# VectorE's order in the expert part: two gated chunks ahead of the last inversion, and a chunk's weighting ahead of the next product

## The chip, the core and the metric

The kernel runs on one core of one Trainium2 chip. The metric is the device time of one execution in microseconds (us), as the median over several executions. TensorE (PE in the rows) multiplies matrices, ScalarE (ACT) applies functions, VectorE (DVE) does elementwise work and reductions, GpSimd (POOL) does elementwise work beside it, and SyncE (SP) issues DMA transfers. Each engine takes its instructions in the order of its own program; between engines they are tied by semaphores only.

## The reference

The input has two batches of 512 tokens with 128 features. A cross attention with 16 heads of 64 reads a context of 154 rows beside the tokens themselves, and its output is added to the input. Then comes a gated mixture of 16 experts plus one shared expert, and this is where the change lies:

```
x = x + xattn(ctx, layernorm(x))            # 16 heads, softmax over 154 + 512 keys
n = layernorm(x)
comb = gate weights of the 4 best experts of 16 (sigmoid scores, 2 of 4 groups)
h = silu(n @ w1[e]) * (n @ w3[e])           # 64 wide, for every expert e
x = x + sum_e comb[:, e] * (h @ w2[e]) + shared expert
```

All of it is in float32.

## The kernel before

**Attention.** The heads are taken in pairs, 8 pairs for each batch, so there are 16 units (numbers 0 to 15). A unit's softmax is left undivided; its row sums go into a bank of PSUM by a product with a matrix of ones (L1007 and L1011 for the last unit, `last_denominators`). VectorE then inverts them in `invert`: a 32x32 transpose of the bank (L629), a reciprocal of one column of each block (L631) and a broadcast transpose back (L633). `norm_out` multiplies the unit's values by the inverse (L640), TensorE projects the result by `wo` (`project_out`, L1018), and VectorE adds that to the running sum (`add_out`, L663).

**Expert part.** The experts are taken two at a time, which gives 8 chunks of 128 hidden rows for each batch, and a ninth, 64 rows, for the shared expert. `CHUNKS` lists the 18 chunks: g = 0 to 7 are batch 0's, 8 and 9 are the shared expert's of batch 0 and of batch 1, and 10 to 17 are batch 1's. For each g:

- `up(g)` on TensorE (L910 to L912): two products of three matmuls each, into one half of two PSUM banks, left and right by turns.
- `silu(g)` on ScalarE (L522).
- `hidden(g)` on VectorE. For batch 0 it is two steps: the second product times the rows of gate weights, into PSUM (L801), and that times the silu, into `hT` (L805). For batch 1, whose gate weights aren't known yet, it is one step, silu times the second product (L792), kept in the tiles `SUM`, `w1s` and `w3s`; `weighted(g)` multiplies the kept tile by the rows of gate weights later (L813).
- `down(g)` on TensorE (L923): adds the chunk to the batch's sum. A matmul with float32 operands shows as two.

`up(g)` waits until `hidden(g - 2)` has read the bank that it writes to (the semaphore `h_part`) and `silu(g - 2)` too.

**Gate weights.** They come back from the gate as a small tile (`combT`), go out to memory (`comb_rows`, L278), and SyncE reads them back as rows that are spread over 64 partitions each, two transfers for each of the 8 chunks (L282), into the tiles `PR` that held the exponentials. Each chunk has a semaphore, `cb_loaded[c]`.

**The order around the change.** Each engine's order is written out by hand. On TensorE, the last unit ends with `up(0)`, the turn of the gate weights, the product of values, `up(1)`, `last_denominators`. Then g runs from 2 to 17: `up(g)`, then `down(g - 2)` for g up to 11. Behind `up(2)` and `down(0)` stands `project_out(15)`; `down(0)` waits for `on_done` of the last unit, since its bank held that unit's values. From g = 15 on, `up(g)` is followed by `down(g - 5)`, and `down(13)` to `down(17)` stand at the end. Before the first of VectorE's `hidden` stand the gate's small steps and `add_out(14)`.

VectorE's loop over g before the change:

```
        invert(UNITS - 1)
        for g in range(len(CHUNKS)):
            hidden(g)

            if g == 1:
                norm_out(UNITS - 1)
...
            elif g >= WEIGH_AT:
                weighted(g - WEIGH_AT + NCH + 1)
        for g in range(len(CHUNKS) - WEIGH_AT + NCH + 1, len(CHUNKS)):
            weighted(g)
        result(1)
```

`WEIGH_AT` is 14 and `NCH` is 9, so the step at g weights chunk g - 4.

Of the kernel before, what the change touches and what calls it, by code (L numbers as in the profile page):

```python
# [19 lines left out]
UNITS = B * PAIRS  # L20
# [19 lines left out]
NCH = CH + 1  # L40
# [4 lines left out]
WEIGH_AT = 14  # L45


def build(nc, ctx, xt, xT, cx, mask, maskT, lngb, wqkv, wo, gate_w, gate_b, w1, w3, w2, ws2, ident, sel, own, out):
# [127 lines left out]
    def up_bank(g, k):  # L176

        return (left, right)[g % 2][k]
# [3 lines left out]
    def routed(g):  # L182

        return g - sum(c == CH for _, c in CHUNKS[:g])

    def kept(g):

        b, c = CHUNKS[g]
        return b == 1 and c < CH
# [3 lines left out]
    def h_tile(g):  # L193

        return h_kept[CHUNKS[g][1]] if kept(g) else hT[g % 3][:, :]

    def den_bank(u):

        return psS[0][:, 0:512] if isinstance(u, int) and u == UNITS - 1 else right[1]

    def value_bank(u):

        return psS[1][:, 0:512] if isinstance(u, int) and u == UNITS - 1 else left[1]
# [335 lines left out]
    def _(dve):  # L539
# [86 lines left out]
        def invert(u):  # L626

            dve.wait_ge(den_done, u + 1)
            nc.vector.transpose(dturn[:, :], den_bank(u)).then_inc(den_turned, 1)  # L629
            dve.wait_ge(den_turned, u + 1)  # L630
            nc.vector.reciprocal(dinv[:, :], dturn[:, :].rearrange("p (j a) -> p j a", a=32)[:, :, 0]).then_inc(den_inv, 1)  # L631
            dve.wait_ge(den_inv, u + 1)
            nc.vector.transpose(rden[:, :].rearrange("p (j a) -> p j a", a=32),  # L633
                                dinv[:, :].unsqueeze(2).broadcast_to([P, S // 32, 32])).then_inc(rden_done, 1)

        def norm_out(u):

            dve.wait_ge(rden_done, u + 1)
            dve.wait_ge(pv_done, u + 1)
            nc.vector.tensor_tensor(on[:, :], value_bank(u), rden[:, :], ALU.mult).then_inc(on_done, 1)  # L640
# [19 lines left out]
        def add_out(u, b):  # L660

            dve.wait_ge(wo_done, u + 1)
            nc.vector.tensor_tensor(acc[:, b, :], acc[:, b, :], out_bank(u), ALU.add).then_inc(acc_done, 1)  # L663
# [22 lines left out]
        def token_stats(b):  # L686

            dve.wait_ge(x2_turned, b + 1)
            stats_of(b, turned_tiles(b)).then_inc(x2_stats, 1)
# [4 lines left out]
        def token_norm(b):  # L694
            dve.wait_ge(x2_sd, b + 1)
            linked(nc.vector.reciprocal(sd[:, b, 0:QT], sd[:, b, 0:QT]))
            for src, rows, k in turned_tiles(b):
                last = nc.vector.tensor_scalar(x2n[:, k, :], src, mv[:, b, k, 0:1], sd[:, b, k:k + 1],
                                               ALU.subtract, ALU.mult)
            last.then_inc(x2_normed, 1)  # L700
# [24 lines left out]
        def gate_groups(b):  # L725

            dve.wait_ge(scores_done, b + 1)

            linked(nc.vector.tensor_scalar(sc[:, :, :], sc[:, :, :], 1.0, None, ALU.add))
            linked(nc.vector.reciprocal(sc[:, :, :], sc[:, :, :]))  # L730
            linked(nc.vector.tensor_tensor(sm_[:, :, :], sc[:, :, :], gbias[:, :].unsqueeze(1).broadcast_to([P, QT, E_N]),
                                           ALU.add))
            sg = sm_[:, :, :].rearrange("p t (g e) -> p t g e", g=GROUPS)
            linked(nc.vector.tensor_reduce(gmx[:, :, :], sg, AX.X, ALU.max))
            other = gmx[:, :, :].unsqueeze(2).broadcast_to([P, QT, GROUPS, GROUPS])
            mine = gmx[:, :, :].unsqueeze(3).broadcast_to([P, QT, GROUPS, GROUPS])
            nc.vector.tensor_tensor(cmp_g[:, :, :, :], other, mine, ALU.is_gt)
            linked(nc.vector.tensor_tensor(eq_g[:, :, :, :], other, mine, ALU.is_equal))

            low = low4[:, :, :].unsqueeze(1).broadcast_to([P, QT, GROUPS, GROUPS])  # L740
            linked(nc.vector.tensor_tensor(eq_g[:, :, :, :], eq_g[:, :, :, :], low, ALU.mult))
            linked(nc.vector.tensor_tensor(cmp_g[:, :, :, :], cmp_g[:, :, :, :], eq_g[:, :, :, :], ALU.add))
            linked(nc.vector.tensor_reduce(keep[:, :, :], cmp_g[:, :, :, :], AX.X, ALU.add))
            linked(nc.vector.tensor_scalar(keep[:, :, :], keep[:, :, :], float(TOPK_GROUPS), None, ALU.is_lt))
            kb = keep[:, :, :].unsqueeze(3).broadcast_to([P, QT, GROUPS, GE])
            linked(nc.vector.tensor_tensor(sg, sg, kb, ALU.mult))
            linked(nc.vector.tensor_scalar(keep[:, :, :], keep[:, :, :], -1.0, BIG, ALU.add, ALU.mult))
            linked(nc.vector.tensor_tensor(sg, sg, kb, ALU.add))
# [20 lines left out]
        def tokens_low(b):  # L769

            dve.wait_ge(x2_high, b + 1)
            nc.vector.tensor_tensor(x2_lo[:, b, :], x2T[:, b, :], x2_hi[:, b, :].bitcast(F32), ALU.subtract)\
                .then_inc(x2_low, 1)

        def hidden(g):
            b, c = CHUNKS[g]
            rows = P if c < CH else INTER
            if g >= 3 and not kept(g):

                dve.wait_ge(y_done, g - 2)  # L780
            h3 = up_bank(g, 1)[0:rows, :]
            h = h_tile(g)[0:rows, :]
            if c == CH:

                dve.wait_ge(sil_done, g + 1)
                nc.vector.tensor_tensor(h, sil[g % 2][0:rows, :], h3, ALU.mult).then_inc(h_done, 1)
                return

            if kept(g):

                dve.wait_ge(sil_done, g + 1)
                nc.vector.tensor_tensor(h, sil[g % 2][:, :], h3, ALU.mult).then_inc(h_part, 1)  # L792
                return

            dve.wait_ge(up_done, g + 1)
            dve.wait_ge(cb_loaded[c], 32 * (b + 1))
            dve.wait_ge(exp_done, UNITS * STU)
            if g > 0:

                dve.wait_ge(h_done, g)  # L800
            nc.vector.tensor_tensor(psS[0][:, 512:1024], h3, cb[b][:, c, :], ALU.mult).then_inc(h_part, 1)  # L801
            dve.wait_ge(h_part, routed(g) + 1)

            dve.wait_ge(sil_done, g + 1)
            nc.vector.tensor_tensor(h, sil[g % 2][:, :], psS[0][:, 512:1024], ALU.mult).then_inc(h_done, 1)  # L805

        def weighted(g):

            b, c = CHUNKS[g]
            h = h_tile(g)  # L810
            dve.wait_ge(h_part, routed(g) + 1)
            dve.wait_ge(cb_loaded[c], 32 * (b + 1))
            nc.vector.tensor_tensor(h, h, cb[b][:, c, :], ALU.mult).then_inc(h_done, 1)  # L813

        def result(b):
            dve.wait_ge(y_done, (b + 1) * NCH)
            nc.vector.tensor_tensor(acc[:, b, :], acc[:, b, :], sum_bank(b), ALU.add).then_inc(res_done, 1)
# [8 lines left out]
        gate_groups(0)  # L826
        gate_experts()
        add_out(UNITS - 2, 1)
        invert(UNITS - 1)
        for g in range(len(CHUNKS)):  # L830
            hidden(g)

            if g == 1:
                norm_out(UNITS - 1)
            elif g == 2:
                add_out(UNITS - 1, 1)
            elif g == 3:
                token_stats(1)
            elif g == 4:
                token_norm(1)  # L840
            elif g == 6:
                tokens_low(1)
            elif g == 7:
                gate_groups(1)
            elif g == 8:
                gate_experts()
            elif g == 12:
                result(0)
            elif g >= WEIGH_AT:
                weighted(g - WEIGH_AT + NCH + 1)  # L850
        for g in range(len(CHUNKS) - WEIGH_AT + NCH + 1, len(CHUNKS)):
            weighted(g)
        result(1)
# [399 lines left out]
```

## Time and profile before

| | |
|---|---|
| median of 3 runs | 377.0 us (376.2 to 381.16) |
| profiled execution, its own time | 377.92 us |
| profiled execution, span | 376.2 us |
| instructions in the span | 5741 |
| expert part in the trace, from `up(0)` to the end of the span | 312.01 to 376.2 us |

The span is the time from the first to the last instruction of the profiled execution; its own time also holds what lies around the span, here 1.7 us. In the rows, a line of the timeline gives an instruction's start and duration in us, and in brackets how long its engine sat idle before it and what ended that.

### The profile page before, as it was taken

The page shows a single profiled execution, that of the slowest core. Times are in us where ns is not written, and L with a number is a line of the kernel's source. Part 1 is how long each engine was busy: PE and PEld are TensorE (multiplying, and loading weights), DVE is VectorE, ACT ScalarE, POOL GpSimd, SP SyncE. Part 2 cuts the span into 40 slices and gives each one's busy share as a digit, 9 for nine tenths or more (in the row PEclk, how much of TensorE's full clock was granted, in tenths as well). Part 3 has the DMA queues.
Part 4 walks back from the last instruction along what each step waited for, and adds up shares of the span by engine and source line. Part 5 has one row for each costly group of instructions (what it writes and reads, how often), then busy time and mean ns, then how long its engine had stood idle before and what let it go on. Part 6 is the DMA issues. An engine that isn't in the chain of part 4 may idle for free.

```text
span 376.2 us, 5741 instructions
## 1 busy us (share of the span) xinstructions
PE 351.3 (93%) x2105; PEld 212.9 (57%) x2105; DVE 257.5 (68%) x440; ACT 177.5 (47%) x224; POOL 214.0 (57%) x126
## 2 busy tenths in 40 slices
PE   0689999999999999999999999999999999799995
PEld 0367574747474747474747465656565554366551
DVE  5877885848484848484849494857576763578564
ACT  2247573727272727272737273636354654047320
POOL 3355979876676758584949494949493906100000
PEclk9999999999999999999999999999999999899999
DMA  6510000000000000000000000000000001500061
GB/s 174 174 34 16 7 16 14 17 28 2 28 2 28 2 28 5 24 9 21 9 21 12 19 16 14 16 14 14 2 14 2 7 2 50 186 2 0 32 205 49
DMA packets 13696, 12.32 MB, mean 33 GB/s; under 512 B 2260, under 2 KB 10952, under 8 KB 13672
## 3 DMA queue, kind: packets, MB, share of 16 engines
q1 hardware_dynamic: 13384, 11.92, 10.3%
q8 instruction: 17, 0.28, 0.3%
q10 hardware_dynamic: 288, 0.07, 0.1%
q14 instruction: 7, 0.06, 0.0%
HBM read 11.39 MB, written 0.59 MB: 32 GB/s over the span
## 4 chain that ended last, share of the span: by engine, by line
PE 82%; DVE 6%; ACT 5%; SPq 2%; DMA 2%; issue 1%; DVEq 0%
PE psS L979 21%; PE psX L989 21%; PE psX L953 6%; PE psS L946 6%; ACT PR L419 5%; PE psX L999 4%; PE psX L1018 3%; PE psS L923 3%; SPq L282 2%; PE psS L928 2%; PE psX L967 2%; DVE nm L649 2%; PE psX L910 1%; PE psS L989 1%; PE psX L912 1%
## 5 line engine op out<-in xcount | busy, mean ns | idle before, releaser
L353 POOL TENSOR_TENSOR SUM<-SUM,PR 128x1024 f32<-128x1024 f32 x62 | 147.2, 2374 | 5.8
L649 DVE TENSOR_REDUCE nm<-psX 128x2 f32<-128x672 f32 x128 | 104.6, 853 | 17.0 <-PE psX L953 15.8
L348 POOL TENSOR_TENSOR SUM<-PR 128x1024 f32<-128x1024 f32 x16 | 38.4, 2399 | 83.4 <-ACT PR L419 71.2
L989 PE MATMUL psX<-PR,V 128*64 128x512 f32 x360 | 83.2, 596 | 0.0
L419 ACT ACTIVATE PR<-psS,kbias 128x1024 f32<-128x1024 f32 x32 | 33.9, 1113 | 93.0 <-PE psS L979 92.9
L419 ACT ACTIVATE PR<-psS 128x1024 f32<-128x1024 f32 x64 | 65.5, 1027 | 12.5 <-PE psS L979 11.5
L629 DVE STREAM_TRANSPOSE dturn<-psX 128x512 f32<-128x512 f32 x15 | 10.8, 717 | 62.8 <-PE psX L999 62.8
L989 PEld LDWEIGHTS psX<-PR,V 128*64 128x64 f32 x360 | 24.6, 137 | 45.2 <-issue 45.2
L953 PE MATMUL psX<-KH,QH 64*128 64x336 f32 x256 | 41.5, 358 | 2.3 <-ACT KH L408 0.9
L979 PE MATMUL psS<-QH,KH 64*128 64x512 f32 x192 | 40.1, 413 | 2.2 <-ACT PR L419 0.2
L953 PEld LDWEIGHTS psX<-KH,QH 64*128 64x128 f32 x256 | 24.2, 186 | 27.0 <-issue 13.7
L979 PE MATMUL psS<-QR,KR 64*128 64x512 f32 x192 | 38.2, 391 | 0.0
L979 PE MATMUL psS<-QH,KL 64*128 64x512 f32 x192 | 38.1, 390 | 0.0
L979 PE MATMUL psS<-QL,KH 64*128 64x512 f32 x192 | 38.0, 390 | 0.0
L658 DVE TENSOR_TENSOR nmw<-nm 128x8 f32<-128x8 f32 x16 | 27.3, 1707 | 0.6
L522 ACT ACTIVATE sil<-psX 128x512 f32<-128x512 f32 (+1 forms) x18 | 10.7, 597 | 31.7 <-PE psX L912 31.7
L946 PE MATMUL psS<-wv,kvT 128*128 128x128 f32 x192 | 25.4, 285 | 0.0
L946 PEld LDWEIGHTS psS<-wv,kvT 128*128 128x128 f32 x192 | 24.6, 200 | 0.8 <-issue 0.8
L979 PEld LDWEIGHTS psS<-QH,KH 64*128 64x128 f32 x192 | 18.2, 184 | 10.5 <-ACT PR L419 8.1
L910 PE MATMUL psX<-x_hi,w_hi 128*128 128x512 f32 (+1 forms) x36 | 19.0, 527 | 2.8 <-DVE psS L801 2.5
L979 PEld LDWEIGHTS psS<-QR,KR 64*128 64x128 f32 x192 | 18.3, 184 | 4.0
L979 PEld LDWEIGHTS psS<-QH,KL 64*128 64x128 f32 x192 | 18.2, 184 | 4.0
(183 smaller groups left out, 483.5 us busy)
## 6 DMA issues: line engine op xcount, KB each, us to landing
PR<-comb_rows SPq DMA_DIRECT2D x32, 128.0 KB, 2.9
wqk<-in_wqkv SPq DMA_DIRECT2D x16, 128.0 KB, 2.0
wv<-in_wqkv SPq DMA_DIRECT2D x16, 64.0 KB, 1.8
wop<-in_wo SPq DMA_DIRECT2D x16, 64.0 KB, 1.7
w1s<-in_w SPq DMA_DIRECT2D x1, 544.0 KB, 5.1
w3s<-in_w SPq DMA_DIRECT2D x1, 544.0 KB, 7.8
x_tok<-in_xt SPq DMA_DIRECT2D x2, 256.0 KB, 3.5
acc<-in_xT SPq DMA_DIRECT2D x1, 512.0 KB, 8.4
```

What stands on the lines that cost most here:

```text
L348: nc.gpsimd.tensor_tensor(s[:, :, :], pr[:, 0], pr[:, 1], ALU.add).then_inc(sum_step if tiles > 2 else sum_done, 1)
L353: nc.gpsimd.tensor_tensor(s[:, :, :], s[:, :, :], pr[:, t], ALU.add)\
L419: nc.scalar.activation(PR[par][:, n, :, :].rearrange("p h s -> p (h s)"), psS[n % 2][:, :], ACT.Exp, scale=SCALE, **bias)\
L649: nc.vector.tensor_reduce(nm2[:, n // 2, n % 2, :], psX[n % 2][:, :].rearrange("p (h n) -> p h n", h=2)[:, :, 0:HALF], AX.X, ALU.max, nega ...
L658: nc.vector.tensor_tensor(nmw[:, :, :, 0], nm2[:, :, 0, :], nm2[:, :, 1, :], ALU.min).then_inc(joined, 1)
L910: nc.tensor.matmul(dst, w13_hi[:, k, cols], x2_hi[:, b, :], start=True, stop=False)
L923: nc.tensor.matmul(sum_bank(b), w2s[0:rows, c, :], h_tile(g)[0:rows, :], start=first, stop=last)\
L946: last = nc.tensor.matmul(psS[1][:, P * t:P * t + P], kvT[:, b, at:at + P], wv[:, :], start=True, stop=True)
L953: last = nc.tensor.matmul(psX[n % 2][:, 512 * h:512 * h + HALF], QH[par][r, P * t:P * t + P], KH[par][r, HALF * a:HALF * a + HALF], start= ...
L979: last = nc.tensor.matmul(psS[n % 2][:, 512 * h:512 * h + S], k[r, :], q[r, :], start=j == 0, stop=j == len(parts) - 1)
L989: last = nc.tensor.matmul(value_bank(u)[cols, :], V[par][:, j, cols], PR[par][:, j, h, :], start=j == 0, stop=j == KT - 1)
L999: last = nc.tensor.matmul(den_bank(u)[DH * h:DH * h + DH, :], ones[:, :], SUM[par][:, h, :], start=True, stop=True)
```

## The change

Two things are moved in VectorE's loop. `invert(15)` goes from ahead of the loop to behind `hidden(1)`, so VectorE takes the products of chunks 0 and 1 first. And for g from 14 to 17, `weighted(g - 4)` stands ahead of `hidden(g)` instead of behind it. No instruction is added or taken away, and no other engine's order changes.

```diff
--- before.py
+++ after.py
@@ -826,11 +826,13 @@
         gate_groups(0)
         gate_experts()
         add_out(UNITS - 2, 1)
-        invert(UNITS - 1)
         for g in range(len(CHUNKS)):
+            if g >= WEIGH_AT:
+                weighted(g - WEIGH_AT + NCH + 1)
             hidden(g)
 
             if g == 1:
+                invert(UNITS - 1)
                 norm_out(UNITS - 1)
             elif g == 2:
                 add_out(UNITS - 1, 1)
@@ -846,8 +848,6 @@
                 gate_experts()
             elif g == 12:
                 result(0)
-            elif g >= WEIGH_AT:
-                weighted(g - WEIGH_AT + NCH + 1)
         for g in range(len(CHUNKS) - WEIGH_AT + NCH + 1, len(CHUNKS)):
             weighted(g)
         result(1)
```

On VectorE, at the passage from attention to the expert part: the row sums' bank is `psS`, `dturn`, `dinv` and `rden` are the steps of `invert(15)`, `hT` the hidden tile of a chunk of batch 0, and `on` the normalised output of the last unit.

```order
+L801 TENSOR_TENSOR psS<-psX,PR 128x512
+L805 TENSOR_TENSOR hT<-sil,psS 128x512
+L801 TENSOR_TENSOR psS<-psX,PR 128x512
+L805 TENSOR_TENSOR hT<-sil,psS 128x512
 L629 STREAM_TRANSPOSE dturn<-psS 128x512
 L631 RECIPROCAL dinv<-dturn 128x16
 L633 STREAM_TRANSPOSE rden<-dinv 128x512
-L801 TENSOR_TENSOR psS<-psX,PR 128x512
-L805 TENSOR_TENSOR hT<-sil,psS 128x512
-L801 TENSOR_TENSOR psS<-psX,PR 128x512
-L805 TENSOR_TENSOR hT<-sil,psS 128x512
 L640 TENSOR_TENSOR on<-psS,rden 128x512
```

The four steps of chunks 0 and 1 have moved from behind the three steps of the inversion to ahead of them; `norm_out` stays behind both.

On VectorE, at g = 14 and 15: L792 is `hidden` (kept in `SUM` for g = 13, in `w1s` for g = 14 and 15), L813 is `weighted`.

```order
 L817 TENSOR_TENSOR acc<-acc,psS 128x512
 L792 TENSOR_TENSOR SUM<-sil,psX 128x512
+L813 TENSOR_TENSOR SUM<-SUM,PR 128x512
 L792 TENSOR_TENSOR w1s<-sil,psX 128x512
 L813 TENSOR_TENSOR SUM<-SUM,PR 128x512
```

The weighting of chunk 10 now stands ahead of the product of chunk 14; that of chunk 11, which comes next, was behind the product of chunk 15 and is now ahead of it.

On VectorE, at the end: the product of chunk 17 goes into `w3s`, and the `L813` rows on `w1s` and `w3s` weight chunks 14 to 17.

```order
 L813 TENSOR_TENSOR SUM<-SUM,PR 128x512
 L792 TENSOR_TENSOR w3s<-sil,psX 128x512
-L813 TENSOR_TENSOR SUM<-SUM,PR 128x512
 L813 TENSOR_TENSOR w1s<-w1s,PR 128x512 x2
 L813 TENSOR_TENSOR w3s<-w3s,PR 128x512 x2
```

The weighting of chunk 13 no longer stands between the product of chunk 17 and the last four weightings.

## Rows read from the trace of the kernel before

**Rows 1.** Page, part 1: busy time and share of the span.

```profile
PE 351.3 (93%) x2105; PEld 212.9 (57%) x2105; DVE 257.5 (68%) x440; ACT 177.5 (47%) x224; POOL 214.0 (57%) x126
```

**Rows 2.** Timeline, 316 to 330 us: start, duration, engine, line, [idle before].

```profile
316.63 10.27 SPq L282 DMA_DIRECT2D PR<-comb_rows  x16
...
321.33 0.60 ACT L522 ACTIVATE sil<-psX 128x512 f32<-128x512 f32 x1 [4.40 <-PE psX L912]
...
322.99 1.03 PE L1011 MATMUL psS<-SUM,ones 128*64 128x512 f32 x4
...
324.06 0.72 DVE L629 STREAM_TRANSPOSE dturn<-psS 128x512 f32<-128x512 f32 x1 [9.90 <-PE psS L1011]
...
325.10 0.71 DVE L633 STREAM_TRANSPOSE rden<-dinv 128x512 f32<-128x512 f32 x1
...
325.74 0.67 DVE L801 TENSOR_TENSOR psS<-psX,PR 128x512 f32<-128x512 f32 x1
...
326.55 0.76 PE L910 MATMUL psX<-x_hi,w_hi 128*128 128x512 f32 x1 [2.54 <-DVE psS L801]
...
327.26 0.70 DVE L801 TENSOR_TENSOR psS<-psX,PR 128x512 f32<-128x512 f32 x1
...
328.60 0.68 DVE L640 TENSOR_TENSOR on<-psS,rden 128x512 f32<-128x512 f32 x1
...
329.43 1.26 PE L923 MATMUL psS<-hT,w2s 128*128 128x512 f32 x2
```

**Rows 3.** The rows' tile `PR`, 312 to 377 us: issue to landing of all 32 transfers.

```profile
DMA to landing us min/median/max: 2.7/2.9/4.0
```

**Rows 4.** Chain that ended last, in order of time: start, duration, what.

```profile
330.69 0.86 PE psS L1018 x2
...
335.63 0.86 PE psS L923 x2
...
337.89 0.86 PE psS L923 x2
...
364.13 3.40 DMA PR<-comb_rows
```

**Rows 5.** Timeline, 354 to 374 us.

```profile
354.69 10.04 SPq L282 DMA_DIRECT2D PR<-comb_rows  x16
...
358.59 0.69 DVE L792 TENSOR_TENSOR SUM<-sil,psX 128x512 f32<-128x512 f32 x1
...
360.32 0.69 DVE L792 TENSOR_TENSOR w1s<-sil,psX 128x512 f32<-128x512 f32 x1 [1.05 <-ACT sil L522]
...
360.93 0.68 DVE L813 TENSOR_TENSOR SUM<-SUM,PR 128x512 f32<-128x512 f32 x1
...
361.67 1.13 PE L923 MATMUL psS<-SUM,w2s 128*128 128x512 f32 x2 [0.61 <-DVE SUM L813]
...
367.10 0.69 DVE L792 TENSOR_TENSOR w3s<-sil,psX 128x512 f32<-128x512 f32 x1 [0.96 <-ACT sil L522]
...
367.70 0.68 DVE L813 TENSOR_TENSOR SUM<-SUM,PR 128x512 f32<-128x512 f32 x1
...
368.31 1.29 DVE L813 TENSOR_TENSOR w1s<-w1s,PR 128x512 f32<-128x512 f32 x2
...
368.44 1.13 PE L923 MATMUL psS<-SUM,w2s 128*128 128x512 f32 x2 [1.12 <-DVE SUM L813]
...
373.04 0.69 DVE acc L817
```

**Rows 6.** Windows: stretch, length; busy PE, PEld, DVE, ACT, POOL; granted clock; DMA share, GB/s.

```profile
326.00:327.00 1.00, 0.45 (x1) 0.48 (x2) 0.97 (x2) 0.00 (x0) 0.00 (x0) 0.68 0.58 195
...
327.00:328.00 1.00, 1.00 (x4) 0.71 (x4) 0.83 (x3) 0.00 (x0) 0.00 (x0) 0.50 0.65 154
...
329.00:330.00 1.00, 1.00 (x3) 0.46 (x2) 0.80 (x2) 0.51 (x1) 0.00 (x0) 0.61 0.00 0
...
367.00:368.00 1.00, 0.32 (x1) 0.00 (x0) 0.90 (x2) 0.07 (x1) 0.00 (x0) 1.00 0.31 115
```

## The prediction

> **What bounds the kernel now.** I read the page's first part, then the chain of work that ended last, then the timeline of the two places that the diff touches, and the windows for the clock there. TensorE is busy 351.3 of 376.2 us [rows 1], so a change in VectorE's order is worth only what it takes out of TensorE's few pauses. In the stretch of the change there are three that VectorE ends. The first is the longest: TensorE finishes the row sums at 322.99 + 1.03 = 324.02 and starts `up(2)` at 326.55, after 2.54 us idle, released by L801 [rows 2]. The others are 0.61 us ahead of the L923 at 361.67 and 1.12 us ahead of the L923 at 368.44, both released by L813 [rows 5].
>
> The first pause costs twice. The granted clock is 0.68 in the microsecond from 326, 0.50 in the next (that from 328 reads the same) and 0.61 in that from 329 [rows 6]: half of the two levels, 1.2 instead of 2.4 GHz, after the idle stretch. `up(2)` then takes from 326.55 to the L923 at 329.43 [rows 2], 2.88 us. At the full clock six such matmuls and one `down` take 337.89 - 335.63 = 2.26 us, of which `down` is 0.86 [rows 4], so `up` is 1.40.
>
> Why does VectorE release so late? It sits idle 9.90 us until the row sums are there at 324.06, and the inversion stands in front of everything [rows 2]. Chunk 0's and 1's products wait behind it although their inputs are ready: the silu of chunk 1 starts at 321.33 and lasts 0.60, and the gate weights' rows are read back from 316.63 on, 16 issues in 10.27 us, 0.64 each [rows 2]. Chunk 0 needs the first two, chunk 1 the next two, which begin at 316.63 + 3 x 0.64 = 318.55 at the latest. With the 2.9 us of a median landing, chunk 1's rows are there at 321.5, with the longest, 4.0 us, at 322.55 [rows 3].
>
> **Part one: the products go ahead of the inversion.** Two products of two steps each, 0.70 us a step in a chain [rows 2], are 2.8 us of VectorE. Chunk 0's go into the idle stretch from 320 on. Chunk 1's start when its silu and rows are there, at 321.9 to 322.6, and end 1.4 us later, between 323.3 and 324.0. The row sums end at 324.02, so the inversion starts at 324.06 as before. The cover is the 9.90 us idle; if the rows came later than 322.6, every further microsecond would delay the inversion by one, and with it `norm_out`, `down(0)` and `project_out(15)`.
>
> What that gives on TensorE: `up(2)` needs the bank read by the product of chunk 0, long done, so it starts right behind the row sums, at 324.05, and at the full clock ends at 325.45. Then `down(0)` waits for `norm_out`, and that is what is late next. L633 ends at 325.10 + 0.71 = 325.81, L640 starts some 0.05 later and takes 0.68 [rows 2], so it ends at 326.54, and TensorE goes on 0.06 later (as it does at 361.67 behind the L813 of 360.93 + 0.68 [rows 5]), at 326.60. It stands 1.15 us instead of 2.54 + whatever the clock takes. `down(0)` and `project_out(15)` are 0.86 each plus 0.1 for a start from rest, so `up(3)` begins at 328.4. Before it begins at 330.69 + 0.86 = 331.55 [rows 4]. **The gain there is 3.1 us:** 2.7 from the four VectorE steps that no longer lie between the inversion and `norm_out`, the rest from the clock.
>
> Everything behind is then 3.1 us earlier. `turn(1)`, the gate of batch 1, its weights and their transfers follow from `up(3)` and `add_out(15)` by semaphores only. The one thing with its own time is the transfer of batch 0's rows, whose last landing (316.63 + 10.27 + at most 4.0, about 331) is far ahead of chunk 7. So I count it whole.
>
> **Part two: a weighting ahead of the product.** `weighted(10)` waits for batch 1's rows of chunk 0, and `hidden(14)` to `hidden(17)` are now queued behind such waits. Times in this part are those of the trace of before; the shift of 3.1 applies to all of them. The rows' issues begin at 354.69, 16 in 10.04 us [rows 5], so those of chunk 0 both land by 355.3 + 2.9 = 358.2, at the longest by 359.3. VectorE is through with the product of chunk 13 at 358.59 + 0.69 = 359.28 and then idles 1.05 us until the silu for chunk 14 is there at 360.32 [rows 5]. A step of 0.68 fits in that gap, so `hidden(14)` isn't delayed, and the product that TensorE waits for, 0.61 us, is ready long before.
>
> The same holds for the rest: the rows' pace of 1.26 us a chunk is faster than TensorE's `up` and `down`, which take 2.26. Ahead of the product of chunk 17 VectorE idles 0.96 us [rows 5]; the weighting of chunk 13 takes 0.60 of it (367.10 to 367.70 is the pace of steps that don't depend on each other) [rows 5].
>
> At the end, TensorE has five `down` to do from 368.44 to 373.04, 0.92 each [rows 5]. Before, the weighting of chunk 13 is the first thing behind the product of chunk 17, and `down(13)` starts with it. After the change that of chunk 14 stands in this place, while `down(13)` has already run in the pause. Four instead of five remain: 0.92 us less. VectorE's pace, 0.6 a step, stays ahead of TensorE's. **The gain is 0.61 + 0.92, with 0.1 for a start from rest that falls away at the first pause: 1.6 us.** Bounds: 0.6 if only the first pause closes, 1.9 if every pause released by L813 goes and the L923 start warm.
>
> **The sum.** 3.1 + 1.6 = 4.7. The profiled execution has a span of 376.2 us and 1.7 around it, 377.92 in all, 0.9 above the median of 377.0. Its span would become 371.5, its time 373.2, and by the median the prediction is 377.0 - 4.7 = **372.3 us**.
>
> **The rivals.**
>
> *The clock falls all the same.* A pause of 1.15 us between `up(2)` and `down(0)` stays. If it brings the lower clock, what the windows from 326 to 330 show is lost again: 1 - granted clock, 0.32 + 0.50 + 0.50 + 0.39 = 1.7 us of full-clock work [rows 6]. The time would be 374.0. Against it: the pause of 1.12 us ahead of 368.44 leaves the clock at 1.00 in the microsecond in which it lies [rows 6], and in the first place the clock still reads 0.68 for a microsecond that began almost 2 us after TensorE stopped. The Trainium skill (TensorE: Matmul & The Clock Gate, section "A second HAM failure mode: psum-queue depth-cycling") tells of a kernel in which frequent short pauses between groups of matmuls are enough to swing the clock between its levels; by that rule the sum would be 3.0 instead of 4.7. No pause of this length in the rows here shows it. I give it 0.11.
>
> *VectorE stands in front of rows that are late.* This is the one that ends slower. The first place costs from landings of 4.0 us on, and its gain is gone at 4.0 + 2.7 = 6.7; `hidden(14)` is held up from 359.28 + 0.36 - 355.3, so 4.3 us on. At landings of 8 us, twice the longest, the first place would lose 1.3 and the second hold `hidden(14)` by 3.7, of which some 2.4 were already lost before, when `down(10)` waited for the same rows: 377 + 1.3 + 1.3, about 379.6. Against it: 32 transfers landed in 2.7 to 4.0 us [rows 3], beside the same work. 0.02.
>
> *The first place gives all, the second nothing,* or the reverse: TensorE's pause at 368.44 would remain if `up(17)` came so much earlier that VectorE's idle stretch ahead of chunk 17 closes. 377.0 - 3.1 - 0.6 = 373.3; if, the other way, something between `up(3)` and the weights' return keeps its old time, 377.0 - 1.6 = 375.4. Nothing in the rows holds it. 0.08 together.
>
> *The change doesn't do what it says,* that is, `up(2)` still waits, since the row sums and not the products were what it needed: 377.0. The releaser is L801, so 0.02.
>
> **How the numbers follow.** The forecast, 372.3 with bounds 371.4 to 373.6, has 0.77. Two runs of before lie 0.8 us apart, so a median can be off by that much. The range goes from 370.6 to 375.3 and takes in the clock's case and the second place's loss. A change under 2% (7.5 us, about what a measurement of this kernel can tell from no change) is what every case but the late rows comes to, and those only beyond the price worked out here: faster by more than 2% would need 369.5, 0.04; slower by more than 2%, 0.02; within, 0.94.
>
> **What would show it.** In the profile after: L801 and L805 twice ahead of L629, with L629 still at about 324 and 0 to 2 us idle ahead of it instead of 9.90; L910 right behind L1011; the clock at 1.00 from 326 to 330; L923 at about 326.6; the span's end near 371.5. At the end, L813 ahead of each L792, no pause ahead of `down(10)`, and `down(13)` running before the product of chunk 17 is weighted. A clock under 1.00 between 326 and 330, or an L629 later than 324.5, would make the first sum wrong; an L792 that waits for L282's transfers, the second.

## The result, and the profile after

The changed kernel takes 372.72 us (median of 4 runs, 371.27 to 374.22), the kernel before 376.69 (4 runs, 376.2 to 381.16). The medians lie 4.0 us apart. The ratio of the two, put together from all executions, is 0.9881, with a 95% interval of 0.985 to 0.9913, which is 4.5 us of 376.69; 4.7 were forecast. The profiled execution took 371.98 us, of which 370.2 are the span.

The two spans lie 6.0 us apart, more than the change is worth, since the profiled execution after reached the inversion 1.3 us earlier, at a place that the change doesn't touch (the last section tells where that comes from). So I measure from L629, the first step of `invert(15)`, to the last L817, the result of batch 1, and split that at the second L458, the copy of batch 1's gate weights. The timeline after, around the inversion, answers to [rows 2]:

```profile
319.06 0.70 DVE L801 TENSOR_TENSOR psS<-psX,PR 128x512 f32<-128x512 f32 x1 [6.20 <-issue]
...
320.03 0.60 ACT L522 ACTIVATE sil<-psX 128x512 f32<-128x512 f32 x1 [4.40 <-PE psX L912]
...
320.61 0.70 DVE L801 TENSOR_TENSOR psS<-psX,PR 128x512 f32<-128x512 f32 x1
...
321.35 0.69 DVE L805 TENSOR_TENSOR hT<-sil,psS 128x512 f32<-128x512 f32 x1
...
321.69 1.03 PE L1011 MATMUL psS<-SUM,ones 128*64 128x512 f32 x4
...
322.65 0.50 PE L910 MATMUL psX<-x_hi,w_hi 128*128 128x512 f32 x1
...
322.76 0.72 DVE L629 STREAM_TRANSPOSE dturn<-psS 128x512 f32<-128x512 f32 x1 [0.73 <-PE psS L1011]
...
324.55 0.69 DVE L640 TENSOR_TENSOR on<-psS,rden 128x512 f32<-128x512 f32 x1
...
325.39 1.10 PE L923 MATMUL psS<-hT,w2s 128*128 128x512 f32 x2 [1.09 <-DVE on L640]
...
326.32 1.02 PE L1018 MATMUL psS<-on,wop 128*128 128x512 f32 x2
```

All that was to be seen in [rows 2] has turned round. VectorE has done both products before L629 (the last L805 starts at 321.35), and idles 0.73 us instead of 9.90 ahead of the inversion. TensorE goes on with `up(2)` at 322.65, while the last of the row sums' matmuls, started at 321.69, ends. `down(0)` now waits 1.09 us for L640 alone. In the windows that answer to [rows 6] the granted clock (the last number but two) stays at 1.00 through that pause:

```profile
325.00:326.00 1.00, 0.61 (x2) 0.40 (x3) 0.97 (x3) 0.00 (x0) 0.00 (x0) 1.00 0.52 180
326.00:327.00 1.00, 1.00 (x5) 0.47 (x3) 0.57 (x1) 0.00 (x0) 0.00 (x0) 1.00 0.52 186
327.00:328.00 1.00, 1.00 (x5) 0.69 (x4) 0.62 (x1) 0.00 (x0) 0.00 (x0) 1.00 0.16 61
```

`project_out(15)` starts to stream at 326.49 and takes 0.86 in the chain that ended last, so `up(3)` begins at 327.35, 4.59 us behind L629. Before it was 331.55 - 324.06 = 7.49 [rows 2, 4].

```profile
326.49 0.86 PE psS L1018 x2
```

The end, which answers to [rows 5]:

```profile
354.39 0.69 DVE L792 TENSOR_TENSOR SUM<-sil,psX 128x512 f32<-128x512 f32 x1
...
355.00 0.69 DVE L813 TENSOR_TENSOR SUM<-SUM,PR 128x512 f32<-128x512 f32 x1
...
356.12 0.69 DVE L792 TENSOR_TENSOR w1s<-sil,psX 128x512 f32<-128x512 f32 x1 [0.44 <-ACT sil L522]
...
356.70 1.02 PE L923 MATMUL psS<-SUM,w2s 128*128 128x512 f32 x2
...
361.20 1.88 PE L923 MATMUL psS<-SUM,w2s 128*128 128x512 f32 x4
...
362.03 0.69 DVE L792 TENSOR_TENSOR w3s<-sil,psX 128x512 f32<-128x512 f32 x1 [0.96 <-ACT sil L522]
...
363.38 1.98 PE L923 MATMUL psS<-w1s,w2s 128*128 128x512 f32 x4 [0.29 <-DVE w1s L813]
...
367.11 0.69 DVE L817 TENSOR_TENSOR acc<-acc,psS 128x512 f32<-128x512 f32 x1 [1.99 <-PE psS L923]
```

The weighting of chunk 10 (355.00) stands in the gap ahead of the product of chunk 14, and that still waits for its silu alone, now 0.44 us. L923 at 356.70 has no pause ahead of it. At 361.20 `down(12)` and `down(13)` run in one piece, and the product of chunk 17 comes on VectorE only behind their start, at 362.03. A pause of 0.29 us is left, ahead of `down(14)`. The transfers of the gate weights' rows landed in the same time as in [rows 3]:

```profile
DMA to landing us min/median/max: 2.7/3.0/3.7
```

From L629 to the result it is 367.11 - 322.76 = 44.35 us, before 373.04 - 324.06 = 48.98. **4.63 us less: 2.90 up to the copy of the gate weights, 1.73 behind it.**

### The profile page after: what moved, and what is told of

It reads as the page before. It is cut to its first block, busy times and chain, and to the rows that moved or that the text cites. A ratio compares the mean times of both kernels' runs of the same rounds, so it can differ in the third digit from the quotient of the medians.

```text
span 370.2 us, 5741 instructions
## 1 busy us (share of the span) xinstructions
PE 347.7 (94%) x2105; PEld 210.6 (57%) x2105; DVE 257.5 (70%) x440; ACT 177.5 (48%) x224; POOL 214.0 (58%) x126
## 4 chain that ended last, share of the span: by engine, by line
PE 85%; DVE 6%; ACT 6%; issue 1%; DMA 1%; POOL 1%; DVEq 0%
PE psS L979 22%; PE psX L989 21%; PE psX L953 6%; PE psS L946 5%; ACT PR L419 5%; PE psX L999 4%; PE psX L1018 4%; PE psS L923 3%; PE psX L910 2%; PE psS L928 2%; PE psX L912 2%; PE psX L911 2%; PE psX L967 2%; PE psS L989 1%; PE psS L930 1%; PE psS L929 1%
## 5 line engine op out<-in xcount | busy, mean ns | idle before, releaser
L629 DVE STREAM_TRANSPOSE dturn<-psX 128x512 f32<-128x512 f32 x15 | 10.8, 717 | 62.7 <-PE psX L999 62.7
L946 PE MATMUL psS<-wv,kvT 128*128 128x128 f32 x192 | 24.1, 275 | 0.0
L946 PEld LDWEIGHTS psS<-wv,kvT 128*128 128x128 f32 x192 | 23.4, 191 | 0.7 <-issue 0.7
L910 PE MATMUL psX<-x_hi,w_hi 128*128 128x512 f32 (+1 forms) x36 | 18.5, 514 | 0.2
```

The costliest lines, as they stand in the source:

```text
L910: nc.tensor.matmul(dst, w13_hi[:, k, cols], x2_hi[:, b, :], start=True, stop=False)
L946: last = nc.tensor.matmul(psS[1][:, P * t:P * t + P], kvT[:, b, at:at + P], wv[:, :], start=True, stop=True)
```

## The experiments

Two theories were set against each other at each part. Mine: two gains that don't depend on each other, the first from VectorE's four steps that left the path between inversion and `norm_out`, the second from weightings that fit in VectorE's gaps. The rivals: that the low clock was most of the first loss; that `up(2)` alone or `norm_out` alone matters; that the products queued behind the rows' waits cost something. No kernel leaves out a part of the computation; e3 adds products that nothing reads.

The times of all runs, with three stamps of each profile (us; L458 is the copy of batch 1's weights, L817 the last result) and the two stretches between them. The first two rows are the four executions each of the result; the ratios of e1 to e4 are to 19 further executions of the kernel before (median 376.69), those of e5, e7 and e8 to 17 (376.45), those of e9 to e12 to 23 (376.54). Stamps and stretches come from one profiled execution each:

| run | median (runs) | ratio, 95% interval | L629 | L458 | L817 | first stretch | second stretch |
|---|---|---|---|---|---|---|---|
| before | 376.69 (4) | | 324.06 | 352.49 | 373.04 | 28.43 | 20.55 |
| the change | 372.72 (4) | 0.9881, 0.985 to 0.9913 | 322.76 | 348.29 | 367.11 | 25.53 | 18.82 |
| e1 products first | 374.35 (6) | 0.9946, 0.9924 to 0.9967 | 322.44 | 347.96 | 368.52 | 25.52 | 20.56 |
| e2 weightings first | 374.51 (9) | 0.9935, 0.9901 to 0.9969 | 324.97 | 355.66 | 374.49 | 30.69 | 18.83 |
| e3 clock kept | 377.5 (12) | 1.0009, 0.9989 to 1.0028 | 322.67 | 350.94 | 371.49 | 28.27 | 20.55 |
| e4 chunk 0 first | 374.37 (6) | 0.993, 0.991 to 0.9951 | 324.06 | 350.77 | 369.59 | 26.71 | 18.82 |
| e5 `norm_out` first | 378.49 (10) | 1.0033, 1.0001 to 1.0064 | 324.04 | 354.41 | 374.96 | 30.37 | 20.55 |
| e6 = e2 again | 374.56 (1) | | 322.50 | 350.74 | 369.60 | 28.24 | 18.86 |
| e7 = the change | 371.82 (5) | 0.9866, 0.9845 to 0.9886 | 322.77 | 348.28 | 367.10 | 25.51 | 18.82 |
| e8 `up(3)` ahead | 371.6 (6) | 0.9847, 0.9823 to 0.987 | 324.19 | 348.54 | 366.80 | 24.35 | 18.26 |
| e9 rows late | 376.14 (10) | 0.998, 0.9956 to 1.0003 | 323.77 | 349.29 | 371.86 | 25.52 | 22.57 |
| e10 rows late, products first | 376.23 (10) | 0.9976, 0.9944 to 1.0008 | 324.01 | 349.53 | 373.45 | 25.52 | 23.92 |
| e11 = e8 again | 370.73 (6) | 0.9836, 0.9811 to 0.9862 | 323.89 | 348.24 | 366.53 | 24.35 | 18.29 |
| e12 = the change | 372.53 (6) | 0.9892, 0.9866 to 0.9917 | 322.24 | 347.77 | 366.58 | 25.53 | 18.81 |

**One part at a time (e1, e2, e6).** e1 is the changed kernel with the weightings put back:

```diff
         for g in range(len(CHUNKS)):
-            if g >= WEIGH_AT:
-                weighted(g - WEIGH_AT + NCH + 1)
             hidden(g)
...
+            elif g >= WEIGH_AT:
+                weighted(g - WEIGH_AT + NCH + 1)
```

> The products of chunks 0 and 1 stand ahead of the last inversion; the weightings stand behind the products, as before. My theory (two independent gains): 2.9 us less than before, 373.8 at a median of 376.7, ratio 0.992; the pauses of 0.6 and 1.1 us ahead of L923, released by L813, are still there at the end. Rival (the first gain is given back later, or the second pauses close by themselves): 0 or over 4 us less.

Its first stretch is that of the change (25.52), its second that of before (20.56): 46.08 in all, 2.90 less than before. By the times it is 2.0 less (ratio 0.9946; the interval reaches to 2.9): its six executions fall in two groups, 373.4 to 373.8 and 374.9 to 375.0, which the last section takes up. The pauses of [rows 5] are back to the hundredth:

```profile
357.15 1.12 PE L923 MATMUL psS<-SUM,w2s 128*128 128x512 f32 x2 [0.61 <-DVE SUM L813]
...
363.92 1.12 PE L923 MATMUL psS<-SUM,w2s 128*128 128x512 f32 x2 [1.12 <-DVE SUM L813]
```

e2 is the changed kernel with the inversion put back:

```diff
+        invert(UNITS - 1)
         for g in range(len(CHUNKS)):
...
             if g == 1:
-                invert(UNITS - 1)
                 norm_out(UNITS - 1)
```

> The weightings stand ahead of the products; the inversion stands ahead of both products, as before. My theory: 1.7 us less than before, 375.0 at a median of 376.7, ratio 0.9955; the pause of 2.5 us ahead of L910 and the low clock behind it are still there, the pauses released by L813 are gone. Rival (the second part gives nothing by itself): no difference.

The second stretch is that of the change (18.83); the median is 2.2 us below the kernel before. Its profile is that of an execution of 379.45 us, far above its other eight, in which TensorE ran at the lower clock from the 329th us to past the 335th:

```profile
329.00:335.00 6.00, 5.10 (x9) 2.43 (x8) 3.18 (x5) 0.60 (x1) 0.00 (x0) 0.50 0.07 20
```

A second profile:

> A second profile of the kernel with the weightings ahead of the products and the inversion where it was. My theory: from L629 to the last result (L817) 47.2 us, 1.7 less than the 48.98 of before, if the clock falls once as in the trace of before.

There the stretches are 28.24 and 18.86, in all 47.10. So part one is worth 2.90 and part two 1.73 (20.55 - 18.82), alone as together, and both rivals fall. The expectation had the clock fall as before; it didn't fall here, which brings up the next question.

**What the low clock was worth (e3, e6).** e3 is the kernel before with work for TensorE in its pause:

```diff
             up(1)
             last_denominators(u, par)
+            for _ in range(10):
+                nc.tensor.matmul(psS[1][:, 512:1024], w13_hi[:, 0, 0:P], x2_hi[:, 0, :], start=True, stop=True)
```

> The kernel before, with ten more matmuls of 512 columns on TensorE between the last row sums and up(2), into a bank whose content is overwritten later; their result is not used. They fill most of the pause of 2.5 us. My theory (VectorE's four steps set the time of norm_out, the clock is the smaller share): the clock stays at 1.00, up(2) takes 1.4 instead of 2.9 us, but down(0) still waits for norm_out until 5.3 us behind the start of L629, so only about 0.3 us are gained, ratio 0.999. Rival (the low clock was most of the loss): 1.5 to 1.7 us less, ratio 0.9955.

The timeline of e3 at `norm_out` and `down(0)`:

```profile
322.67 0.72 DVE L629 STREAM_TRANSPOSE dturn<-psS 128x512 f32<-128x512 f32 x1 [9.88 <-PE psS L1011]
...
327.21 0.68 DVE L640 TENSOR_TENSOR on<-psS,rden 128x512 f32<-128x512 f32 x1
...
328.04 1.10 PE L923 MATMUL psS<-hT,w2s 128*128 128x512 f32 x2 [1.25 <-DVE on L640]
```

And its windows there:

```profile
326.00:327.00 1.00, 0.79 (x4) 0.31 (x2) 0.96 (x2) 0.17 (x1) 0.00 (x0) 1.00 0.77 203
327.00:328.00 1.00, 0.00 (x0) 0.00 (x0) 1.00 (x3) 0.42 (x1) 0.00 (x0) 1.00 0.12 47
```

The clock stays at 1.00 and `up(2)` is done early, but TensorE then idles 1.25 us until L640, which starts 327.21 - 322.67 = 4.54 us behind L629, as before (328.60 - 324.06 = 4.54 [rows 2]), and `down(0)` starts 5.37 us behind L629 in both (328.04 - 322.67; 329.43 - 324.06 [rows 2]). The first stretch is 28.27 instead of 28.43, 0.16 less; no gain shows in the times, and the rival's 0.9955 lies outside the interval. e6 says the same without a filler: a pause of 2.54 us as in [rows 2], no fall of the clock, and 28.24.

**What has to stand ahead of the inversion (e4, e5).** e4 is the changed kernel with `invert(15)` behind `hidden(0)`:

```diff
-            if g == 1:
+            if g == 0:
                 invert(UNITS - 1)
+            elif g == 1:
                 norm_out(UNITS - 1)
```

> Both parts of the change, but only chunk 0's product stands ahead of the inversion; chunk 1's stands between the inversion and norm_out. My theory (each step taken out from between the inversion and norm_out counts): up(2) starts right behind the row sums, but down(0) starts 1.3 us later than in the changed kernel, so 3.2 us less than before, 373.5 at 376.7; if the clock falls in the pause of 2.4 us that stays ahead of down(0), up to 1 us of that is lost. Rival (freeing up(2) is what counts): as the changed kernel, 4.5 us less.

Its lines lie one number higher from `up` on (L924 is `down`). Timeline, and the window in which TensorE goes on:

```profile
323.94 0.50 PE L911 MATMUL psX<-x_hi,w_hi 128*128 128x512 f32 x1
...
327.05 0.68 DVE L640 TENSOR_TENSOR on<-psS,rden 128x512 f32<-128x512 f32 x1
...
327.88 1.10 PE L924 MATMUL psS<-hT,w2s 128*128 128x512 f32 x2 [2.28 <-DVE on L640]
```

```profile
328.00:329.00 1.00, 1.00 (x3) 0.52 (x4) 0.97 (x2) 0.00 (x0) 0.00 (x0) 1.00 0.28 96
```

The first stretch is 26.71, 1.72 less than before and 1.18 more than with both products ahead, about the 1.20 by which L640 is later (2.99 us behind L629 instead of 324.55 - 322.76 = 1.79). `up(2)` starts right behind the row sums here as well, so the rival falls. In this profile the clock stayed at 1.00 through 2.28 us of pause.

e5 is the kernel before with `norm_out` moved up:

```diff
         invert(UNITS - 1)
+        norm_out(UNITS - 1)
         for g in range(len(CHUNKS)):
             hidden(g)
-            if g == 1:
-                norm_out(UNITS - 1)
-            elif g == 2:
+            if g == 2:
```

> The kernel before, with norm_out right behind the inversion and ahead of the products of chunks 0 and 1. norm_out is then done 2.7 us earlier, as in the changed kernel, but up(2) waits for chunk 0's first step until 0.7 us later than before. My theory (the gain needs the products done inside VectorE's idle stretch, not norm_out early): down(0) waits for up(2), which starts later and at the low clock, so up to 0.7 us slower than before, ratio 1.000 to 1.002, and from L629 to the last result 49 to 49.7 us instead of 48.98. Rival (the distance from the inversion to norm_out is all that counts): 2.7 us less, ratio 0.993.

Its lines lie one number lower from `up` on (L909 is `up`, L922 `down`). Timeline, and a window further on:

```profile
325.82 0.69 DVE L640 TENSOR_TENSOR on<-psS,rden 128x512 f32<-128x512 f32 x1
...
327.27 0.77 PE L909 MATMUL psX<-x_hi,w_hi 128*128 128x512 f32 x1 [3.27 <-DVE psS L801]
...
329.96 1.91 PE L922 MATMUL psS<-hT,w2s 128*128 128x512 f32 x2
```

```profile
332.00:333.00 1.00, 1.00 (x3) 0.34 (x2) 0.00 (x0) 0.00 (x0) 0.00 (x0) 0.50 0.00 0
```

L640 is as early as in the changed kernel, yet the result is 50.92 us behind L629, slower than before. `up(2)` waits 3.27 us, and `down(0)` behind it starts at 329.96, 5.92 us behind L629 instead of 5.37. The direction was as expected, the size not: the clock stayed at the lower level for over 6 us, longer than the 3 us of [rows 6]. That the order itself is slower is not shown. Two of its ten executions have a mean granted clock of 1.0, and they took 375.07 and 375.42 us, less than the fastest of the 17 of the kernel before beside them (375.64); the other eight, with 0.990 to 0.995, took 376.69 to 380.08. At the full clock `up(2)` takes 1.40, so `down(0)` would start at 327.27 + 1.40 = 328.67, 4.63 us behind L629 instead of 5.37: an estimate of 0.7 us less than before, worked out from these rows. So an early `norm_out` with the products behind it gives some 0.7 us at best, not the rival's 2.7, and in this profile the lower clock took more than that.

**Waiting for late rows (e9, e10).** The rival that was to end slower: VectorE stands in the wait for the rows and the product queued behind it is held. In e9 the changed kernel reads the rows of chunk 0 back later; e10 is e1 with the same edit:

```diff
-            for c in range(CH):
+            for c in (range(CH) if b == 0 else (1, 2, 3, 0, 4, 5, 6, 7)):
```

> The changed kernel, with batch 1's rows of chunk 0 read back fourth instead of first, so they land some 3.9 us later, at about the 358th us in the first profile's time, 3 us after VectorE wants them for the weighting of chunk 10. VectorE stands in that wait with hidden(14) behind it. My theory (TensorE runs down(10) ahead of up(16), so it waits for the same rows in either order, and the product queued behind costs nothing more): from the second combT copy (L458) to the last result (L817) 20.7 us, 1.9 more than 18.82. Rival (the product queued behind the wait costs by itself): 21.5 us or more.

> The same late rows, with the weightings behind the products as in the kernel before (the inversion stays behind chunks 0 and 1). My theory: hidden(14) is on time, down(10) waits for the rows all the same: 21.9 us from the second combT copy to the last result, 1.3 more than the 20.56 of e1, and still 1.2 more than with the weightings first. Rival: less than with the weightings first.

Timelines of e9 and, below, of e10 (L792 at 359.59 and at 357.37 is the product of chunk 14):

```profile
358.98 0.69 DVE L813 TENSOR_TENSOR SUM<-SUM,PR 128x512 f32<-128x512 f32 x1 [2.89 <-DMA PR<-comb_rows]
...
359.59 0.68 DVE L792 TENSOR_TENSOR w1s<-sil,psX 128x512 f32<-128x512 f32 x1
...
359.73 1.97 PE L923 MATMUL psS<-SUM,w2s 128*128 128x512 f32 x2 [1.86 <-DVE SUM L813]
...
360.71 1.42 PE L910 MATMUL psX<-x_hi,w_hi 128*128 128x512 f32 x1
```

```profile
357.37 0.69 DVE L792 TENSOR_TENSOR w1s<-sil,psX 128x512 f32<-128x512 f32 x1 [1.05 <-ACT sil L522]
...
359.81 0.69 DVE L813 TENSOR_TENSOR SUM<-SUM,PR 128x512 f32<-128x512 f32 x1 [1.76 <-DMA PR<-comb_rows]
...
360.56 2.08 PE L923 MATMUL psS<-SUM,w2s 128*128 128x512 f32 x2 [2.46 <-DVE SUM L813]
```

Both are slower than expected, 22.57 and 23.92, and by the time alone e9 would go to the rival. The timeline tells otherwise. In e9 the product of chunk 14 is held until 359.59, but TensorE doesn't wait for it: L910 follows `down(10)` at 360.71 without a pause, and L923 is what waits, 1.86 us, for the weighting. What the expectation left out is the clock. The windows of e9 show it at the lower level for some 3 us:

```profile
360.00:362.00 2.00, 2.00 (x4) 0.87 (x4) 2.00 (x4) 0.00 (x0) 0.00 (x0) 0.50 0.67 197
362.00:364.00 2.00, 2.00 (x7) 1.52 (x6) 0.07 (x1) 0.10 (x1) 0.00 (x0) 0.68 0.76 254
```

(1 - 0.50) x 2 + (1 - 0.68) x 2 = 1.6 us, and with the 1.9 of the wait that is nearly the 22.57 - 18.82 = 3.75 that e9 lost against 18.82. In e10 the product was on time; TensorE waits 2.46 us, falls to the same clock, and the second stretch is 1.35 longer than e9's. Not all of that is the order: the rows landed 0.6 us later in this execution, L813 at 359.81 - 349.53 = 10.28 us behind L458 instead of 358.98 - 349.29 = 9.69, so some 0.8 are left where 1.2 were expected. By the medians the two don't differ (376.14 and 376.23). So the queue order shows no cost of its own here even when the rows are late; a late row costs what `down(10)` waits, and again what the clock takes.

**A faster order (e8, e11, beside e7, e12).** TensorE takes `up(3)` ahead of `down(0)`, which fills the pause of 1.09 us, and the last weightings go further ahead:

```diff
         for g in range(2, len(CHUNKS)):
-            up(g)
+            if g != 3:
+                up(g)
+            if g == 2:
+                up(3)
...
-            if g >= WEIGH_AT:
-                weighted(g - WEIGH_AT + NCH + 1)
+            for k in {14: (10,), 15: (11,), 16: (12, 13), 17: (14, 15)}.get(g, ()):
+                weighted(k)
             hidden(g)
...
-        for g in range(len(CHUNKS) - WEIGH_AT + NCH + 1, len(CHUNKS)):
+        for g in (16, 17):
             weighted(g)
```

> The changed kernel once more, beside the next one. Theory: from L629 to the last result 44.35 us as in its first profile, ratio to before 0.988.

> The changed kernel, with up(3) ahead of down(0) and project_out(15) on TensorE, and with the weightings of chunks 13, 14 and 15 one or two places earlier still (chunks 12 and 13 ahead of the product of 16, chunks 14 and 15 ahead of that of 17). My theory: the pause of 1.1 us ahead of down(0) closes (up(3) fills it), worth 1.0, and TensorE runs down(14) and down(15) without the pause of 0.3 us, worth 0.3 to 0.5: 1.3 to 1.5 us less than the changed kernel, from L629 to the last result 43 us, ratio to before 0.984. Rival (up(3) ahead delays down(0) and with it add_out(15) and the turn of batch 1 by as much as it saves): as the changed kernel.

> The kernel of e8 again, beside the changed one. Theory: from L629 to the last result 42.6 us, as in e8, against 44.3; by the median 1.7 us less than the changed kernel, as far as the start-up (the time of L629, early or late by 1.4 us) is the same in both.

> The changed kernel a third time. Theory: from L629 to the last result 44.3 us, ratio to before 0.987.

From L629 to the result 42.61 and 42.64 us, against 44.33 and 44.34 of the changed kernel in e7 and e12: 1.7 less, of which 1.2 in the first stretch and 0.5 in the second. The medians differ by 0.2 between e7 and e8 and by 1.8 between e12 and e11, since the start-up of each execution differs by about as much. In e12 the change has three executions at 371.5 to 371.9 and three at 373.2 to 373.3; this kernel has in e11 three at 370.0 to 370.2 and three at 371.3 to 371.6. It is the fastest of all, 0.9836 of the kernel before (0.9811 to 0.9862) in e11. The timeline of e8 shows what is next: with the rows in their usual order, VectorE for the first time waits for a row's transfer, 0.45 us, ahead of the weighting of chunk 17.

```profile
326.97 1.02 PE L923 MATMUL psS<-hT,w2s 128*128 128x512 f32 x2
...
364.11 0.69 DVE L813 TENSOR_TENSOR w3s<-w3s,PR 128x512 f32<-128x512 f32 x1 [0.45 <-DMA PR<-comb_rows]
```

## Why the prediction was right

**The first sum** (3.1 us; measured 2.90). Its mechanism is shown by e1, e3 and e4: VectorE's steps between the inversion and `norm_out` set `down(0)`. e5 shows the condition: the products have to be done inside VectorE's idle stretch, since behind `norm_out` they hold `up(2)`, and `down(0)` behind it. The cover held: the product of chunk 1 with its rows started at 320.61, before the silu of 320.03 was done, and the inversion waited 0.73 us for the row sums. The pause ahead of `down(0)` was 1.09 where 1.15 was worked out. The missing 0.2 us are two small terms that were taken too short: `down(0)` starts 0.15 us behind the end of L640 (325.39 - 325.24) where 0.06 was taken, and from there to `up(3)` it is 1.96 (327.35 - 325.39) where 1.8 was taken. They come out of the share left for "the rest from the clock", some 0.4 of the 3.1, which e3 puts at 0.16.

**"The first pause costs twice"** was the weakest step. The windows did show half the clock and `up(2)` did take twice its time, but `down(0)` stood behind `norm_out`, not behind `up(2)`: L640 ended at 329.28 and `down(0)` began at 329.43 [rows 2]. The slow `up(2)` lay beside VectorE's chain and cost nearly nothing. The sum didn't hang on it, since it was made from `norm_out` on.

**The second sum** (1.6 us; measured 1.73, between the bounds of 0.6 and 1.9). The gaps took the weightings, the first pause closed, and four instead of five `down` stand behind the last product. Its two terms came out a little apart from the sum: `down(10)` starts 0.77 us sooner behind L458 (356.70 - 348.29 instead of 361.67 - 352.49 [rows 5]) where 0.61 was read, and from there to the result it is 0.96 less (10.41 instead of 11.37) where 0.92 and 0.1 were. That both sums together came within 0.1 of the measured 4.63 is partly luck, since the first was 0.2 too high and the second 0.1 too low.

**The rivals.** In the three profiles of the changed kernel the clock did not fall in the pause of 1.09 us (that of e7 holds no record of the granted clock, but has the same first stretch), nor in e4's of 2.28. The kernel described in the Trainium skill (TensorE: Matmul & The Clock Gate, section "A second HAM failure mode: psum-queue depth-cycling") has frequent short pauses; there is one such pause here, and alone it did not swing the clock in these profiles. e9, e5 and the kernel before show that a single pause of 1.86 to 3.27 us can be followed by the lower clock. Late rows: made by hand in e9 they cost, through TensorE's own wait and not through the queue; in the changed kernel they were in time.

## What to carry to other kernels

When an engine sits idle for one operand, look at what stands behind it in its queue with its inputs ready; but it pays only for steps that leave the path to the next wait, and it has to be worked out which of two waits ends last (here `norm_out`, not `up(2)`). A product that is needed late can go into the gap in which its engine waits for the next one's input, as long as the gap is longer than the step. Where executions differ from each other by about what an edit gives, measure it between two stamps that enclose it.

## What the runs showed of the hardware that was not expected

**The same pause, two clocks.** The kernel before had a pause of 2.54 us ahead of `up(2)`, and the clock fell to the lower level behind it. e6 has the same pause, 2.54 us, and the clock stayed (timeline, and the window behind the pause):

```profile
324.99 0.48 PE L910 MATMUL psX<-x_hi,w_hi 128*128 128x512 f32 x1 [2.54 <-DVE psS L801]
```

```profile
326.00:327.00 1.00, 0.63 (x3) 0.19 (x1) 0.97 (x2) 0.33 (x1) 0.00 (x0) 1.00 0.54 180
```

And it stayed low for about 3 us in the profile before, for over 6 in e2's first and in e5's, with first stretches of 28.43, 30.69 and 30.37 us against 28.24 where it didn't fall. So the length of a pause alone didn't decide in these runs. The price of the lower clock was 0.2 us in one (28.43 - 28.24) and 2.4 in another (30.69 - 28.24, the same kernel); e5's has another order. The mean granted clock of single executions says the same: of 59 further ones of the kernel before, 22 have 1.0 and 37 have 0.995 or less, and in e2, with the same pause, seven of nine have 0.999. What decides is left open. With the pause closed to 1.09 us, 14 of the 15 executions of the change have 0.999 or 1.0, and the first stretch is 25.51 to 25.53 in all its profiles. One, of 374.22 us, has 0.991, and no profile tells where its clock fell.

**The start-up comes in two kinds.** At about 19 us, all profiles have the same twelve matmuls (L946; one line off in e4 and e5). The rows of the groups by line, from 18.6 to 23 us, of before and, below, of after:

```profile
L946 PE MATMUL psS<-wv,kvT 128*128 128x128 f32 x12 | 2.9, 434 | 0.0
```

```profile
L946 PE MATMUL psS<-wv,kvT 128*128 128x128 f32 x12 | 1.6, 284 | 0.0
```

Little more than half the pace in the one: 2.9 us for the twelve instead of 1.6. The granted clock reads 1.00 in both there, but in the one it stands for nothing: the trace's record of the granted clock begins at 22.57 us in the profile before, behind these matmuls, and at 17.88 in that after, ahead of them. It begins at 21.95 to 22.77 us in all profiles with a mean of 418 to 434 ns for one matmul, and at 16.71 to 17.93 in those with 284 (e7's has none). With 284 ns L629 follows at 322.2 to 322.8, with 418 to 434 ns at 323.8 to 324.2, save for e2's first profile (284 ns, but a mean granted clock of 0.74 between 20 and 30 us). That is 1.3 us and more between executions of one kernel, before any of this change begins, and it is why the two profiles shown lie 6.0 us apart while the change is worth 4.6.
